# Down products of sixteen expert tiles from fp32 matmuls to three fp32r passes

### What is the reference?

```python
def _swiglu(t, wa, wb, wo):
    h = jax.nn.silu(t @ wa.T) * (t @ wb.T)
    return h @ wo.T
...
for e in range(N_EXPERTS):
    w_e = jnp.sum(jnp.where(indices == e, weights, 0.0), axis=-1)
    y = y + _swiglu(t, w1[e], w3[e], w2[e]) * w_e[:, None]
z = _swiglu(t, sw1, sw3, sw2)
return (y + z).reshape(shape)
```

### What does the change do?

The down products of the 16 fixed tiles take fp32r halves of the hidden values and of the down weights, nine matmuls in place of three in fp32. ScalarE writes the high halves of the down weights (two pieces) and of the hidden tile, and evacuates the down result, which VectorE did before. VectorE writes the low halves of the hidden tile and of the first two chunks of the weights; GpSimd writes those of the last chunk, ahead of the scatter of the tile before. The low halves stand in the slot in place of the landed weights. The orders of ScalarE and VectorE in the loop change with this. The further tiles keep the old form.

```diff
@@ -247,9 +247,15 @@
         xg = at(8888, ROW)
         hmoe = at(9416, 3 * P)
         hmoeT = at(9800, 3, P)
+        hmoe_r = at_r(9800, 3, P), at_r(3968, 3, P)
+        e2_hi = at_r(7808, 2, D), at_r(31488, D)
+        e2_lo = [(at_r(A_W[i] + 2816, 2, D), at_r(A_W[i] + 2816 + 2 * D, D)) for i in range(NSLOT)]
+        land_d2 = [nc.alloc_sbuf_tensor_at(f"land_d{i}", [P, 3 * D], F32, offset=base + 4 * (A_W[i] + 2816))
+                   for i in range(NSLOT)]
+        e2_f = [(shaped(w[:, 0:2 * D], (2, D)), w[:, 2 * D:3 * D]) for w in land_d2]
         smoe = at(10184, EI)
         xgT = at(47616, KC, P)
-        xgT_r = at_r(47616, KC, P), at_r(31000, KC, P)
+        xgT_r = at_r(47616, KC, P), at_r(30960, KC, P)
         A_XR = 44288
         xr = [at(A_XR + i * ROW, ROW) for i in range(NSLOT)]
         yr = [at(A_XR + 4 * ROW + i * D, D) for i in range(2)]
...
@@ -544,9 +551,8 @@
                 sp.dma_start(xr[e % NSLOT], xs_dram[e * P:(e + 1) * P, :]).then_inc(up_ld[e % 2], 16)
 
             def load_down(e):
-                w = A_W[e % NSLOT] + 2816
-                sp.dma_start(at(w, 2, D), e2_in[e, 0:2 * P, :].rearrange("(c p) d -> p c d", p=P)).then_inc(dn_ld[e % 2], 16)
-                sp.dma_start(at(w + 2 * D, D, rows_=EI - 2 * P), e2_in[e, 2 * P:EI, :]).then_inc(dn_ld[e % 2], 16)
+                sp.dma_start(e2_f[e % NSLOT][0], e2_in[e, 0:2 * P, :].rearrange("(c p) d -> p c d", p=P)).then_inc(dn_ld[e % 2], 16)
+                sp.dma_start(e2_f[e % NSLOT][1][0:EI - 2 * P], e2_in[e, 2 * P:EI, :]).then_inc(dn_ld[e % 2], 16)
 
             load_up(0)
             load_up(1)
...
@@ -1173,15 +1179,22 @@
                                   arena[:, bass.ds(w + (k * 2 * EI + j * EI), EI)], start=k == 0, stop=k == KC - 1)
                 last.then_inc(gu_mm, 1)
 
+            def down_first(e):
+                pe.wait_ge(hx_sv, e + 1)
+                if e > 0:
+                    pe.wait_ge(d_sv, e)
+                pe.wait_ge(e2_low, 2 * e + 2)
+                lo = e2_lo[e % NSLOT]
+                for c, z in enumerate(E_CHUNKS):
+                    w = (e2_hi[0][:, c], lo[0][:, c]) if c < 2 else (e2_hi[1][0:z], lo[1][0:z])
+                    last = product(ps[:, 3, :], [([half[0:z, c, :] for half in hmoe_r], w)], begins=c == 0, ends=c == 2)
+                last.then_inc(d_mm, 1)
+
             def down_expert(n):
                 w = A_E + n % NSLOT * 4352
                 pe.wait_ge(hx_sv, n + 1)
-                if isinstance(n, int) and n < NE:
-                    pe.wait_ge(dn_ld[n % 2], 32 * (n // 2 + 1))
-                else:
-                    pe.wait_ge(w_landed, n * 2 + 2)
-                if not (isinstance(n, int) and n == 0):
-                    pe.wait_ge(d_sv, n)
+                pe.wait_ge(w_landed, n * 2 + 2)
+                pe.wait_ge(d_sv, n)
                 for c, z in enumerate(E_CHUNKS):
                     last = mm(ps[:, 3, :], hmoeT[0:z, c, :], arena[0:z, bass.ds(w + (2816 + c * D), D)],
                               start=c == 0, stop=c == 2)
...
@@ -1209,11 +1222,11 @@
                     rows_first(n + 1)
                 else:
                     rows_T(n + 1)
-                down_expert(n - 1)
+                down_first(n - 1)
                 hidden_T(n)
             up_expert(NE)
             rows_T(NE + 1)
-            down_expert(NE - 1)
+            down_first(NE - 1)
             hidden_T(NE)
             with pe.Fori(NE + 1, last1) as n:
                 up_expert(n)
...
@@ -1533,10 +1546,33 @@
                     act.wait_ge(gu_mm, e - 1)
                 elif e == 1:
                     act.wait_ge(scattered, 16 * 2 * NT)
-                for part in e13_part[e]:
-                    fn(part[0], part[2], ACT.Copy).then_inc(w_high, 1)
+                expert_high_half(e, 0)
+
+            def expert_high_half(e, i):
+                part = e13_part[e][i]
+                fn(part[0], part[2], ACT.Copy).then_inc(w_high, 1)
+
+            def down_high(e, i):
+                if i == 0:
+                    act.wait_ge(dn_ld[e % 2], 32 * (e // 2 + 1))
+                    if e > 0:
+                        act.wait_ge(d_mm, e)
+                    fn(e2_hi[0], e2_f[e % NSLOT][0], ACT.Copy).then_inc(e2_high, 1)
+                else:
+                    fn(e2_hi[1][0:EI - 2 * P], e2_f[e % NSLOT][1][0:EI - 2 * P], ACT.Copy).then_inc(e2_high, 1)
+
+            def tile_high(e):
+                act.wait_ge(hx_tr, e + 1)
+                fn(hmoe_r[0], ps[:, 7, 0:3 * P].rearrange("p (c t) -> p c t", c=3), ACT.Copy).then_inc(h_high, 1)
+
+            def out_first(e):
+                act.wait_ge(d_mm, e + 1)
+                if e >= 2:
+                    act.wait_ge(y_st, 16 * (e - 1))
+                fn(yr[e % 2], ps[:, 3, :], ACT.Copy).then_inc(d_sv, 1)
 
             expert_high(0)
+            expert_high_half(0, 1)
             act.wait_ge(tables_set, 1)
             last3, last2, last1, tiles = counts(act)
...
@@ -1567,14 +1603,28 @@
             act.wait_ge(h_low, MC + 5)
             fn(h4_kept[0:96], hsh[4][1][0:96, BEFORE * P:TOK].bitcast(F32), ACT.Copy).then_inc(h_high, 1)
             expert_high(1)
-            for n in range(NE - 1):
+            expert_high_half(1, 1)
+            act.wait_ge(y_mm, 3 * NT + BEFORE)
+            for n in range(NE):
                 silu_tile(n)
-                rows_high(n + 1)
+                if n + 1 < NE:
+                    rows_high(n + 1)
+                else:
+                    rows_save(n + 1)
+                    place(n + 2)
                 if n + 2 < NE:
                     expert_high(n + 2)
-            act.sem_inc(xs_rdy, NE)
-            place(NE)
-            with act.Fori(NE - 1, last2) as n:
+                down_high(n, 0)
+                tile_high(n)
+                down_high(n, 1)
+                if n + 2 < NE:
+                    expert_high_half(n + 2, 1)
+                if n >= 1:
+                    out_first(n - 1)
+                if n == NE - 2:
+                    act.sem_inc(xs_rdy, NE)
+                    place(NE)
+            with act.Fori(NE, last2) as n:
                 silu_tile(n)
                 rows_save(n + 1)
                 place(n + 2)
...
@@ -2078,9 +2128,23 @@
 
             def expert_low(e):
 
-                for i, part in enumerate(e13_part[e]):
-                    dve.wait_ge(w_high, nth("sh2") + 2 * e + i + 1)
-                    v.tensor_tensor(part[1], part[2], part[0].bitcast(F32), ALU.subtract).then_inc(w_low, 1)
+                for i in range(2):
+                    expert_low_half(e, i)
+
+            def expert_low_half(e, i):
+                part = e13_part[e][i]
+                dve.wait_ge(w_high, nth("sh2") + 2 * e + i + 1)
+                v.tensor_tensor(part[1], part[2], part[0].bitcast(F32), ALU.subtract).then_inc(w_low, 1)
+
+            def down_low_first(e):
+                dve.wait_ge(e2_high, 2 * e + 1)
+                v.tensor_tensor(e2_lo[e % NSLOT][0], e2_f[e % NSLOT][0], e2_hi[0].bitcast(F32), ALU.subtract
+                                ).then_inc(e2_low, 1)
+
+            def tile_low(e):
+                dve.wait_ge(h_high, MC + 10 + e)
+                v.tensor_tensor(hmoe_r[1], ps[:, 7, 0:3 * P].rearrange("p (c t) -> p c t", c=3),
+                                hmoe_r[0].bitcast(F32), ALU.subtract).then_inc(hx_sv, 1)
 
             expert_low(0)
...
@@ -2139,11 +2203,12 @@
                     row_ends(n + 1)
                 if n == 0:
                     shared_out(BEFORE - 1)
-                else:
-                    out_first(n - 1)
-                tile_hidden_save(n)
                 if n + 2 < NE:
-                    expert_low(n + 2)
+                    expert_low_half(n + 2, 0)
+                tile_low(n)
+                down_low_first(n)
+                if n + 2 < NE:
+                    expert_low_half(n + 2, 1)
             tile_hidden(NE)
             row_ends(NE + 1)
             out_first(NE - 1)
...
@@ -2283,7 +2348,16 @@
                 pool.indirect_dma_start(y_dram, bass.IndirectOffsetOnAxis(to_row[:, 0:1], 0), yr[0], None
                                         ).then_inc(y_st, 16)
 
+            def down_low_last(e):
+                z = EI - 2 * P
+                pool.wait_ge(e2_high, 2 * e + 2)
+                nc.gpsimd.tensor_tensor(e2_lo[e % NSLOT][1][0:z], e2_f[e % NSLOT][1][0:z],
+                                        e2_hi[1][0:z].bitcast(F32), ALU.subtract).then_inc(e2_low, 1)
+
+            down_low_last(0)
             for e in range(NE):
+                if e + 1 < NE:
+                    down_low_last(e + 1)
                 scatter_first(e)
             with pool.Fori(NE, last1) as n:
                 scatter(n)
```

More of the change, by code:

```diff
@@ L294, in flamingo @@
         rows_ld = sem("rows_ld")
-        down_ld = sem("down_ld")
+        e2_high = sem("e2_high")
+        e2_low = sem("e2_low")
         w_high = sem("w_high")
@@ L509, in _ @@
```

(4 more changed lines are left out.)

### What did one profiled run look like?

How to read it: one execution, slowest core, us unless ns; L and a number is a source line. 1 busy time by engine, 2 the same in 40 slices (tenths; PEclk the granted TensorE clock), 3 DMA queues, 4 the chain that set the end, 5 groups by cost and what they waited for, 6 DMA issues and landing times.

```text
span 898.1 us, 15883 instructions
## 1 busy us (share of the span) xinstructions
PE 874.7 (97%) x6704; PEld 723.0 (81%) x6704; DVE 486.0 (54%) x782; ACT 348.1 (39%) x509; POOL 149.7 (17%) x148
## 2 busy tenths in 40 slices
PE   5999999999999999999999999999999999999797
PEld 5978888888888888778999888998898877777456
DVE  6555444445444546884344344746665577774225
ACT  5643333343333334654333211445542644442100
POOL 0023222222322223010100000022005122221110
PEclk9999999999999999999999999999999999999999
DMA  9011010101020102059700100244503799998807
GB/s 344 21 36 36 1 36 1 36 1 36 1 83 2 36 31 89 1 154 293 248 1 1 47 1 0 95 117 163 194 1 118 258 393 354 357 361 295 298 37 268
DMA packets 32167, 108.74 MB, mean 121 GB/s; under 512 B 3906, under 2 KB 5954, under 8 KB 28386
## 3 DMA queue, kind: packets, MB, share of 16 engines
q1 hardware_dynamic: 26562, 89.35, 28.8%
q0 software_dynamic: 4672, 16.82, 5.6%
q10 hardware_dynamic: 864, 1.57, 0.5%
HBM read 89.02 MB, written 18.71 MB: 120 GB/s over the span
## 4 chain that ended last, share of the span: by engine, by line
PE 76%; DMA 9%; issue 7%; DVE 5%; ACT 2%; DVEq 0%; ACTq 0%; POOLq 0%
PE ps L661 19%; PE ps L662 18%; PE ps L663 18%; DMA token_rows<-arena,to_row 8%; PE ps L745 3%; PE ps L760 2%; PE ps L979 2%; PE ps L978 2%; PE ps L980 2%; PE ps L1186 2%; PE ps L793 1%; PE ps L1172 1%; PE ps L732 1%; DMA arena<-token_rows 1%; PE ps L1012 1%
## 5 line engine op out<-in xcount | busy, mean ns | idle before, releaser
L661 PE MATMUL ps<-arena_r 128*125 128x512 f32 (+2 forms) x544 | 203.7, 375 | 3.6 <-DVE arena_r L1615 2.9
L662 PE MATMUL ps<-arena_r 128*125 128x512 f32 (+2 forms) x544 | 198.4, 365 | 0.0
L663 PE MATMUL ps<-arena_r 128*125 128x512 f32 (+2 forms) x544 | 198.0, 364 | 0.0
L661 PE MATMUL ps<-hT,arena_r 128*128 128x448 f32 (+1 forms) x368 | 136.2, 370 | 0.5 <-DVE hT L1645 0.3
L662 PE MATMUL ps<-hT,arena_r 128*128 128x448 f32 (+1 forms) x368 | 134.9, 367 | 0.0
L663 PE MATMUL ps<-hT,arena_r 128*128 128x448 f32 (+1 forms) x368 | 134.9, 367 | 0.0
L661 PEld LDWEIGHTS ps<-arena_r 128*125 128x125 f32 (+1 forms) x544 | 102.1, 188 | 20.7 <-DVE arena_r L1615 3.3
L663 PEld LDWEIGHTS ps<-arena_r 128*125 128x125 f32 (+1 forms) x544 | 102.0, 187 | 13.8
L662 PEld LDWEIGHTS ps<-arena_r 128*125 128x125 f32 (+1 forms) x544 | 102.1, 188 | 12.3
L1260 ACT ACTIVATE arena<-arena,mbias,mscale 125x448 f32<-125x448 f32 x96 | 66.2, 753 | 99.2 <-DVE arena L1721 99.2
L1721 DVE TENSOR_SCALAR arena<-ps 125x1344 f32<-125x1344 f32 x32 | 49.8, 1556 | 61.2 <-PE ps L745 61.2
(11 more groups left out here) (255 smaller groups left out, 1297.4 us busy)
## 6 DMA issues: line engine op xcount, KB each, us to landing
land_e<-in_e SPq DMA_DIRECT2D x16, 1408.0 KB, 7.6
arena<-in_e SPq DMA_DIRECT2D x21, 512.0 KB, 7.4
sorted_rows<-arena POOLq DMA_DIRECT2D x1, 7453.0 KB, 57.4
arena<-in_e SPq DMA_DIRECT2D x5, 1408.0 KB, 6.5
land_c<-in_ctx SPq DMA_DIRECT2D x8, 752.0 KB, 4.3
arena<-sorted_rows SPq DMA_DIRECT2D x21, 257.0 KB, 9.1
land_w<-in_gu SPq DMA_DIRECT2D x8, 512.0 KB, 16.2
arena<-in_e SPq DMA_DIRECT2D x21, 192.0 KB, 8.7
```

The source lines that it names most:

```text
L661: mm(into, a[0], w[0], start=begins and i == 0, stop=False)
L662: mm(into, a[0], w[1], start=False, stop=False)
L663: last = mm(into, a[1], w[0], start=False, stop=ends and i == len(operands) - 1)
```

### What were the times without the change?

| | |
|---|---|
| median of 3 runs (lowest to highest) | 890.93 us (890.68 to 894.48) |
| profiled execution: its own time, its span | 899.91 us, 898.1 us |
| TensorE busy, share of the span | 874.7 us, 97% |
| VectorE | 486.0 us, 54% |
| ScalarE | 348.1 us, 39% |
| GpSimd | 149.7 us, 17% |
| chain that ended last, by engine | TensorE 76%, DMA 9%, issue 7%, VectorE 5%, ScalarE 2% |
| of it, the scatter of result rows (token_rows) | 8% |

### What was expected?

TensorE and the DMA engines were taken as both full in the fixed tiles; 8.3 us saved on TensorE would give 882.6 us, but lagging scatters and a later first scatter leave about 1 us: 890 us, range 881 to 899.

### Faster or slower?

Run time went up by 0.66%.

The changed kernel takes 899.76 us (median of 7 runs, 893.97 to 902.83) against 893.07 us for the kernel before, measured beside it. The ratio is 1.0066, with a 95% interval of 1.0039 to 1.0093: slower by 0.4 to 0.9%. One of the seven runs of the kernel before took 3950.24 us; the median of the other six is 892.03 us.

A forecast was written before the change was run, and what follows sets the result against it.

The forecast's parts named there:

- The matmuls: Fixed tiles, TensorE: nine fp32r matmuls, 2.07 us, replace one fp32 down product of 2.59 us, saving 0.52 us a tile.
- VectorE and ScalarE stay near 6 us a tile: Fixed tiles: VectorE gains 1.18 us and loses 0.69; ScalarE gains 1.86 and about 0.7 us; both fit into 6.75 us.
- the 8.3 us saved on TensorE: Over 16 fixed tiles, 882.6 us if TensorE alone set the end; lagging scatters leave about 1 us of gain.
- the wait: After the fixed tiles: the scatter of 843.69 us still holds the chain for 6.78 us.
- The late evacuation: Evacuation moves to the end of ScalarE's tile; first scatter starts some 3 us later, taking back part of the gain.
- The forecast's way to the slower side: Down product waits for late evacuation and GpSimd's low halves behind lagging scatters: 897 us; slower by over 0.5% had chance 0.32.

The follow-up runs named there:

- four versions with full loads: Changed kernel 899.76 us; its edits: without GpSimd's subtraction 897.31, that subtraction on VectorE 902.81, evacuation earlier in ScalarE's tile 897.26 us.
- light loads: Down-weight loads of fixed tiles 4 to 15 left out: kernel before 892.24 us, changed kernel 888.80, changed kernel without GpSimd's subtraction 883.76.

### Why was the prediction right and wrong?

It forecast 890 us (881 to 899), a gain of about 1 us and no clear change. The measured median is 899.76 us against 893.07, slower by 0.66%, just outside the range. Of the distance to 890 us, 2.1 us are the kernel before itself, whose median had been 890.93 us.

**The main cause.** From 716 to 812 us the DMA engines are full and move 35.2 MB in the kernel before and in the changed one, and the scatters of result rows, each issued after the one before it has landed, lag behind the tiles: they start 7.9 us apart, and 7.2 to 7.3 us apart once fewer bytes are loaded. None of the four versions with full loads gained (897 to 903 us): what the arithmetic saves turns into late scatters, and these into stops of engines on the path. With the down weights of 12 tiles no longer loaded, 704 of 2369 KB a tile, the kernel before stayed at 892.24 us, while the changed kernel went from 899.76 to 888.80 us, and the changed kernel without GpSimd's subtraction from 897.31 to 883.76 us. The slowdown needs the full DMA engines; it is not in the arithmetic.

**The matmuls: right.** The saving was put at 0.52 us a tile, 6.75 us in place of 7.27. Where nothing else stops it TensorE makes a tile in 6.73 us in place of 7.21, and with light loads and no GpSimd subtraction 15 tiles took 100.26 us against 107.19.

**That VectorE and ScalarE stay near 6 us a tile and fit into 6.75 us: a step that failed, for VectorE.** Its new subtraction was sized at 1.18 us from the columns. Alone it takes 1.22 us. Beside GpSimd's subtraction it takes 2.3 us, and 2.9 us when a late scatter's issue stands right ahead of that, so that VectorE needs 7.00 to 7.59 us a tile, more than the 7.21 us of before in the second case. The prediction costed GpSimd's third of the work as if it ran beside VectorE for nothing. The Trainium skill, "SBUF — State Buffer", section "Who interferes with whom", states that a VectorE instruction with two SBUF inputs contends with a GpSimd instruction that reads SBUF, and that the order of issue decides which of the two blocks. The trace agrees: VectorE's takes 1.22 us alone and 2.3 us when GpSimd's came first; and when VectorE's came first, GpSimd's took 2.27 us in place of 1.3. This step alone doesn't make the outcome: with GpSimd's subtraction left out the kernel took 897.31 us, still slower than the kernel before.

**That the 8.3 us saved on TensorE are lost to lagging scatters but for about 1 us: right in kind, too small in size, and the step that decided the outcome.** The waits were sized to stop at the gain. They ate all of it and 6.7 us more, in two ways. First, in the tiles. In seven tiles of the changed kernel a late scatter puts GpSimd's issue right ahead of its subtraction, and these tiles take 7.59 us. The 15 tiles take 110.09 us against 107.17 before, and 105.19 us with light loads. Second, behind the tiles. The first further tile waits for the last scatter: 3.46 us in the profiled run, then 5.48 us for six matmuls that otherwise take 2.6 us. The kernel before had this wait too in its profiled run of 899.91 us, with 5.03 us and 4.53 us. Taking both off that run (5.0 and 4.53 - 2.6 = 1.9 us) leaves 893 us, its usual time. With 704 KB a tile less to load its trace has no such wait, and its median of 892.24 us is the usual one. So it is likely that the changed kernel meets this wait in most runs and the kernel before in few; that is argued from these numbers and the spread of the runs, and was not traced run by run. The prediction had read the wait from that one long run of the kernel before, as if every run had it.

Where VectorE is freed, late scatters stop the tiles in another way. The evacuation, moved to ScalarE, is in line ahead of the next SiLU; without GpSimd's subtraction it waited 9.6 us for scatters between 716 and 812 us, and with that subtraction on VectorE 8.7 us. TensorE idled 6.4 us in both, and the granted clock fell to 0.89 after the gaps. In the changed kernel itself the evacuation never waited for a scatter in that stretch.

**The late evacuation: right in size, not shown to be the cause.** The first scatter was forecast 3 us late, and is 3.6 us late. With the evacuation moved earlier in ScalarE's tile the time was 897.26 us, which the intervals don't separate from 899.76 us, and the first scatter came only 0.6 us earlier, because GpSimd then had other work in front of it. The forecast's way to the slower side, 897 us, had the right engines in it: late evacuation and GpSimd's halves in line with lagging scatters. But the price was paid mostly by VectorE, and TensorE waited for GpSimd's half just once, 1.5 us.

**Moving the contended work is no cure.** With GpSimd's subtraction put on VectorE, everything computed, VectorE no longer stood still and the time was 902.81 us, the longest median, though its interval overlaps that of the changed kernel. Its tiles came 6.7 us apart up to 763 us and then 8 to 9.5 us apart; that they stop harder because they reach the scatters' limit sooner is argued and not shown.

### What carries over to other kernels?

Before costing a faster stage, compare bytes and rate of the DMA engines in that stretch. Here they were full: a change of arithmetic only moved the waits, and its gain came through once fewer bytes were loaded. When work is spread over VectorE and GpSimd, don't count the second engine as free: here two subtractions at the same moment, 1.22 and 1.29 us alone, took 2.3 us, nearly their sum and not the longer one. And look twice before a copy that waits for a store to land goes ahead of other work on an engine that feeds TensorE: here TensorE idled 6.4 us behind one once VectorE was freed. Last, compare the profiled run with the median before a wait in it is counted on: here some 7 us of it were most likely not in the usual run.

### What did the runs show of the hardware that was not expected?

GpSimd's scatter issue is held up by VectorE as well. With light loads in the kernel before it meets two subtractions of VectorE in a row in 13 of 16 tiles and takes 2.0 us there, and 0.98 us in the other three, where they are not beside it. GpSimd of that kernel:

```profile
803.07 2.04 POOL L2275 DMA_INDIRECT token_rows<-arena,to_row  x1 [4.45 <-DVE arena L2119]
810.27 2.04 POOL L2275 DMA_INDIRECT token_rows<-arena,to_row  x1 [4.44 <-DVE arena L2119]
820.04 0.98 POOL L2275 DMA_INDIRECT token_rows<-arena,to_row  x1 [7.00 <-DMA token_rows<-arena,to_row]
```

VectorE doesn't pay for that: its two subtractions (L2086) take 3.15 us in these tiles as in the others.

```profile
802.64 3.15 DVE L2086 TENSOR_TENSOR arena_r<-land_e,arena_r 128x1408 fp32r<-128x1408 f32 x2
```

So the issue alone doesn't explain the 2.9 us of the changed kernel, where GpSimd's subtraction follows right behind it; how the two share the time there was not taken apart.
